# A four-layer graph network: 214 instead of 216 groups of tiles in each pass, and dense layers on pairs of node chunks

## What was changed

The number of groups becomes `NL` = 214, the smallest that covers `TMAX`; the loops end with a rest of 2 groups (of four) or 6 groups (of eight), and every semaphore value that counted `NG` groups counts `NL`. `FT` holds 128 partitions: even chunks lie on the lower 64, odd chunks on the upper 64, so that 7 units of two chunks replace 13 chunks. Weights and biases of the dense layers and `w_pq` are loaded twice, once for each half, which makes 18 more loads at the start. A chunk's matmul reads and writes the partitions of its half; ScalarE's activation and VectorE's residual add take a unit in one instruction; a layer's matmul waits for the unit that it reads. The transposes into `FT` become matmuls with the identity that write to the chunk's half. The second pass's edge loads no longer wait for the last residual.

```diff
 NG = TT // U
+NL = -(-TMAX // U)
+REST4, REST8 = NL - (NG // 4 - 1) * 4, NL - (NG // 8 - 1) * 8
 OFF = 4
...
 NCH = len(CHUNKS)
+UNITS = -(-NCH // 2)
 LH = D + NB5 + 1
...
         tail_cells = lambda slot: slot[:, 0:13 * P].rearrange("p (c x) -> p c x", c=13)
-        FT = [arena[0:D, n * NP:(n + 1) * NP] for n in range(3)]
+        FT = [arena[:, n * UNITS * CH * P:(n + 1) * UNITS * CH * P] for n in range(3)]
+        assert 3 * UNITS * CH * P <= 2 * NP
         edge = arena[:, 2 * NP:12 * CE + TT]
...
                 mlp_name[f"r{r}_{s}"] = (f"r{r}_W{s}", f"r{r}_b{s}")
-        w_mlp = {m: sb(f"w_{m}", [D, D]) for m in MLPS}
-        b_mlp = {m: sb(f"b_{m}", [D, 1]) for m in MLPS}
-        w_pq = sb("w_pq", [D, 2 * D])
+        w_mlp = {m: sb(f"w_{m}", [2 * D, D]) for m in MLPS}
+        b_mlp = {m: sb(f"b_{m}", [2 * D, 1]) for m in MLPS}
+        w_pq = sb("w_pq", [2 * D, 2 * D])
+
+        def unit(t, u):
+
+            if u < UNITS - 1:
+                return t[:, u * CH * P:(u + 1) * CH * P]
+            return t[0:D, u * CH * P:u * CH * P + CHUNKS[-1][1] * P]
+
+        def of_chunk(t, c, at=0):
+
+            return halves(t, c % 2)[:, at:at + CHUNKS[c][1] * P]
+
+        def feat(t, c):
+
+            return of_chunk(t, c, c // 2 * CH * P)
+
+        def chunks_upto(u):
+
+            return min(2 * u + 2, NCH)
         w_ew = sb("w_ew", [KA, HEADS + 2 * D])
...
                 if k:
-                    sp.wait_ge(f_res, NCH * 4)
-                    sp.wait_ge(l_msg, NG + OFF)
-                    sp.wait_ge(l_oht, NG + OFF)
+                    sp.wait_ge(l_msg, NL + OFF)
+                    sp.wait_ge(l_oht, NL + OFF)
                 for n in range(4):
                     load_edges(k, 0, n)
+
...
             def node_rows(k, i, n):
-                hold(pool, l_idx, i * 4 + (k * NG + n + 1))
+                hold(pool, l_idx, i * 4 + (k * NL + n + 1))
                 gathers(q_table[k], gat4, l_gat, n)
...
                     node_rows(k, 0, n)
-                with loop(pool, 1, NG // 4) as i:
+                with loop(pool, 1, NG // 4 - 1) as i:
                     for n in range(4):
                         node_rows(k, i, n)
+                for n in range(REST4):
+                    node_rows(k, NG // 4 - 1, n)
...
                 wn, bn = mlp_name[m]
-                load(w_mlp[m][:], a["L2_gnn_" + wn])
-                load(b_mlp[m][:], a["L2_gnn_" + bn].rearrange("(d o) -> d o", o=1))
-            load(w_pq[:, 0:D], a["L2_gnn_We"][0:D, :])
-            load(w_pq[:, D:2 * D], a["L2_gnn_We"][D:2 * D, :])
+                for n in range(2):
+                    load(halves(w_mlp[m], n), a["L2_gnn_" + wn])
+                    load(halves(b_mlp[m], n), a["L2_gnn_" + bn].rearrange("(d o) -> d o", o=1))
+            for n in range(2):
+                load(halves(w_pq, n)[:, 0:D], a["L2_gnn_We"][0:D, :])
+                load(halves(w_pq, n)[:, D:2 * D], a["L2_gnn_We"][D:2 * D, :])
             act.wait_ge(v_wz, 1)
...
                 act.wait_ge(n_tr, NCH * TR_L2 + c + 1)
-                act.copy(FT[0][:, c0_ * P:(c0_ + n) * P], bank[c % 2][0:D, 0:n * P]).then_inc(n_cp, 1)
+                act.copy(feat(FT[0], c), of_chunk(bank[c % 2], c)).then_inc(n_cp, 1)
             def layer_act(j, m, dst):
-                for c, (c0_, n) in enumerate(CHUNKS):
-                    act.wait_ge(f_mm, NCH * j + c + 1)
-                    act.activation(dst[:, c0_ * P:(c0_ + n) * P], bank[2 + c % 2][0:D, 0:n * P], ACT.Silu,
-                                   bias=b_mlp[m][:, 0:1]).then_inc(f_act, 1)
+                for u in range(UNITS):
+                    rows = slice(0, 2 * D if u < UNITS - 1 else D)
+                    act.wait_ge(f_mm, UNITS * j + u + 1)
+                    act.activation(unit(dst, u), bank[2 + (UNITS * j + u) % 2][rows, 0:unit(dst, u).shape[1]], ACT.Silu,
+                                   bias=b_mlp[m][rows, 0:1]).then_inc(f_act, 1)
             def propagate_act(k):
-                G = k * NG
+                G = k * NL
                 def distance(i, n):
-                    act.wait_ge(l_lo[n], i * (16 * SPLIT) + (k * (NG // 4) + 1) * 16 * SPLIT)
+                    act.wait_ge(l_lo[n], i * (16 * SPLIT) + (k * turns(n) + 1) * 16 * SPLIT)
                     act.activation(lo_bc[n], lo_bc[n], ACT.Abs, bias=neg_p[:, 0:1]).then_inc(l_abs, 1)
...
-            def transposes(tr, wait_h, src=h, width=D):
+            def transposes(tr, wait_h, src=h, width=D, spread=False):
...
                     for j in range(n):
-                        last = nc.tensor.transpose(bank[c % 2][0:width, j * P:(j + 1) * P], src[:, c0_ + j, :], ident[:])
+                        if spread:
+                            last = mm(halves(bank[c % 2], c % 2)[:, j * P:(j + 1) * P], src[:, c0_ + j, :], ident[:], start=True, stop=True)
+                        else:
+                            last = nc.tensor.transpose(bank[c % 2][0:width, j * P:(j + 1) * P], src[:, c0_ + j, :], ident[:])
                     last.then_inc(n_tr, 1)
...
-            chunk = transposes(TR_L2, 3)
+            chunk = transposes(TR_L2, 3, spread=True)
             for c in range(NCH):
...
             def layer_pe(j, m, src, ready, value):
-                pe.wait_ge(ready, value)
-                for c, (c0_, n) in enumerate(CHUNKS):
-                    if c >= 2:
-                        pe.wait_ge(f_act, NCH * j + c - 1)
-                    mm(bank[2 + c % 2][0:D, 0:n * P], w_mlp[m][:], src[:, c0_ * P:(c0_ + n) * P],
-                       start=True, stop=True).then_inc(f_mm, 1)
+                for u in range(UNITS):
+                    pe.wait_ge(ready, value(u))
+                    if UNITS * j + u >= 2:
+                        pe.wait_ge(f_act, UNITS * j + u - 1)
+                    for c in range(2 * u, chunks_upto(u)):
+                        last = mm(of_chunk(bank[2 + (UNITS * j + u) % 2], c), halves(w_mlp[m], c % 2), feat(src, c), start=True, stop=True)
+                    last.then_inc(f_mm, 1)
             def propagate(k):
-                G = k * NG
+                G = k * NL
...
             def ft(c, j):
-                return FT[1][:, (c * CH + j) * P:(c * CH + j + 1) * P]
-
-            layer_pe(0, "h", FT[0], n_cp, NCH * (TR_L2 + 1))
-            pe.wait_ge(f_act, NCH)
-            project(EV_PQ, ft, w_pq[:], 2 * D)
+                return feat(FT[1], c)[:, j * P:(j + 1) * P]
+
+            copied = lambda tr: lambda u: NCH * tr + chunks_upto(u)
+            units = lambda j: lambda u: UNITS * j + u + 1
+            pq = lambda c: halves(w_pq, c % 2)
+
+            layer_pe(0, "h", FT[0], n_cp, copied(TR_L2))
+            pe.wait_ge(f_act, UNITS)
+            project(EV_PQ, ft, pq, 2 * D)
             pe.wait_ge(n_ev, NCH * (EV_PQ + 1))
...
             propagate(0)
-            chunk = transposes(TR_MEAN, 4)
+            chunk = transposes(TR_MEAN, 4, spread=True)
             for c in range(NCH):
                 chunk(c)
-            layer_pe(1, "r1_1", FT[1], n_cp, NCH * (TR_MEAN + 1))
-            layer_pe(2, "r1_2", FT[2], f_act, NCH * 2)
-            layer_pe(3, "m", FT[1], f_res, NCH)
-            layer_pe(4, "r2_1", FT[1], f_res, NCH * 2)
-            layer_pe(5, "r2_2", FT[2], f_act, NCH * 5)
-            layer_pe(6, "r3_1", FT[1], f_res, NCH * 3)
-            layer_pe(7, "r3_2", FT[2], f_act, NCH * 7)
-            pe.wait_ge(f_res, NCH * 4)
-            project(EV_PQ + 1, ft, w_pq[:], 2 * D)
+            layer_pe(1, "r1_1", FT[1], n_cp, copied(TR_MEAN))
+            layer_pe(2, "r1_2", FT[2], f_act, units(1))
+            layer_pe(3, "m", FT[1], f_res, units(0))
+            layer_pe(4, "r2_1", FT[1], f_res, units(1))
+            layer_pe(5, "r2_2", FT[2], f_act, units(4))
+            layer_pe(6, "r3_1", FT[1], f_res, units(2))
+            layer_pe(7, "r3_2", FT[2], f_act, units(6))
+            pe.wait_ge(f_res, UNITS * 4)
+            project(EV_PQ + 1, ft, pq, 2 * D)
             for c, (c0_, n) in enumerate(CHUNKS):
...
                 for j in range(n):
-                    last = nc.tensor.transpose(bank[c % 2][:, j * D:(j + 1) * D], ft(c, j), ident[0:D, 0:D])
+                    o = c % 2 * D
+                    last = nc.tensor.transpose(bank[c % 2][:, j * D:(j + 1) * D], ft(c, j), ident[o:o + D, o:o + D])
                 last.then_inc(n_tr, 1)
...
                 if k:
-                    groups(1, NG // 4 - 1)
+                    groups(1, NG // 4 - 2)
                 else:
...
                     dve.wait_ge(d_tab[1], 16)
-                    groups(FB, NG // 4 - 1)
+                    groups(FB, NG // 4 - 2)
                 for n in range(4):
-                    group(NG // 4 - 1, n, more=False, last=n == 3)
-                gather_sums(NG // 4 - 1, 3)
+                    group(NG // 4 - 2, n, more=n < REST4)
+                for n in range(REST4):
+                    group(NG // 4 - 1, n, more=False, last=n == REST4 - 1)
```

(54 more changed lines are left out.)

## What the kernel has to compute

```python
h = jnp.maximum(_layernorm(x), 0.0)
# L2: _mlp1(x, W, b) = silu(x @ W + b);  _res(h, ..) = h + _mlp1(_mlp1(h, W1, b1), W2, b2)
def _propagate(h, edge_attr, edge_index, We, be, Wl):
    x_i = h[edge_index[0]]
    x_j = h[edge_index[1]]
    x_edge = jnp.concatenate([x_i, x_j, edge_attr], axis=-1)
    x_edge = _mlp1(x_edge, We, be)
    x_edge = edge_attr @ Wl * x_edge
    x_p = _seg_mean(x_edge, edge_index[0], h.shape[0])
    return x_p + h
res_h = nodes
h = _mlp1(nodes, Wh, bh)
h = _propagate(h, edge_attr, edge_index, We, be, Wl)
h = _res(h, r1_W1, r1_b1, r1_W2, r1_b2)
h = _mlp1(h, Wm, bm)
h = h + res_h
h = _res(h, r2_W1, r2_b1, r2_W2, r2_b2)
h = _res(h, r3_W1, r3_b1, r3_W2, r3_b2)
h = _propagate(h, edge_attr, edge_index, We, be, Wl)
# L3: attention over the same edges: scores, a segment maximum, a segment softmax, a segment sum
```

## Where the time went without the edit

| | before |
|---|---|
| median of 3 runs | 13,832.53 us (13,831.42 to 13,838.11) |
| profiled execution: its own time | 13,845.22 us |
| profiled execution: span | 13,843.5 us |
| GpSimd busy | 9,553.0 us (69%) |
| TensorE busy | 9,124.3 us (66%) |
| VectorE busy | 7,459.0 us (54%) |
| ScalarE busy | 3,827.0 us (28%) |
| chain that ended last: gathers of the passes (L793) | 24% of the span |
| dense layers between the passes | 8,871.1 to 9,015.3 us of the span |

### Profiler output for the unedited kernel

How to read it: one execution, slowest core, us unless ns; L and a number is a source line. 1 busy time by engine, 2 the same in 40 slices (tenths; PEclk the granted TensorE clock), 3 DMA queues, 4 the chain that set the end, 5 groups by cost and what they waited for, 6 DMA issues and landing times.

```text
span 13843.5 us, 199525 instructions
## 1 busy us (share of the span) xinstructions
PE 9124.3 (66%) x43992; PEld 6407.8 (46%) x43993; DVE 7459.0 (54%) x18791; ACT 3827.0 (28%) x8556; POOL 9553.0 (69%) x8478
## 2 busy tenths in 40 slices
PE   0266665776663679897666666766666656667676
PEld 0011112222111345554666666466666655666666
DVE  8876665777761220101343333333343348999998
ACT  0144445444410111111222222222222222333332
POOL 0168887888886766564777777467777757777774
PEclk9999999999996779898555555555555555665665
DMA  9942222222226999799644444244444438999996
GB/s 380 406 90 19 20 19 14 20 20 20 20 14 216 379 354 324 278 325 219 110 106 104 103 103 104 54 97 104 104 105 104 104 82 171 178 177 177 177 179 128
DMA packets 1476698, 1975.29 MB, mean 143 GB/s; under 512 B 1005691, under 2 KB 1023803, under 8 KB 1410045
## 3 DMA queue, kind: packets, MB, share of 16 engines
q1 hardware_dynamic: 744700, 1265.08, 34.4%
q0 software_dynamic: 454160, 346.91, 14.8%
q10 hardware_dynamic: 277362, 357.67, 8.1%
HBM read 1466.26 MB, written 503.63 MB: 142 GB/s over the span
## 4 chain that ended last, share of the span: by engine, by line
POOL 41%; issue 20%; DMA 13%; PE 11%; SPq 7%; DVE 6%; ACT 1%; DVEq 1%; POOLq 0%; ACTq 0%
POOL gat L793 24%; POOL adj L745 14%; DMA b_row<-acc 5%; PE bank L1230 4%; DMA adj<-put_n,put_at 4%; POOL rec_src L731 4%; SPq L684 3%; DMA arena<-adj 2%; SPq L691 2%; DMA rec_src<-pay,ring_i 2%; DVE arena L1585 1%; PE same L1374 1%; PE bank L1118 1%; SPq L679 1%; PE same L1165 1%
## 5 line engine op out<-in xcount | busy, mean ns | idle before, releaser
L793 POOL DMA_INDIRECT gat<-q_table,ring_i x3456 | 3482.4, 1008 | 1368.9 <-issue 1051.5
L745 POOL DMA_INDIRECT adj<-put_n,put_at x1632 | 2558.5, 1568 | 1276.2 <-DVE put_at L1669 660.1
L1396 PE MATMUL bank<-onehot_t,onehot 128*128 128x64 f32 x6912 | 1585.0, 424 | 1424.8 <-DVE acc L1887 973.6
L731 POOL DMA_INDIRECT rec_src<-pay,ring_i x1632 | 1740.1, 1066 | 866.9 <-issue 491.3
L1396 PEld LDWEIGHTS bank<-onehot_t,onehot 128*128 128x128 f32 x6912 | 1507.1, 331 | 1501.7 <-DVE acc L1887 850.9
L793 POOL DMA_INDIRECT arena<-h_table,ring_i x1728 | 1753.6, 1015 | 629.4 <-issue 503.3
L1300 PE MATMUL same<-onehot 32*128 32x512 f16 x3264 | 1680.0, 616 | 620.7 <-DVE onehot L1640 392.8
L1648 DVE TENSOR_SCALAR_CACHE_REDUCE onehot<-same 128x128 bf16<-128x128 f32 (+3 forms) x1632 | 1232.6, 755 | 867.0 <-PE same L1302 816.4
L1386 PE MATMUL bank<-hs,arena 128*128 x6912 | 1565.3, 422 | 89.7 <-ACT arena L1020 89.6
L1386 PEld LDWEIGHTS bank<-hs,arena 128*128 128x128 f32 x6912 | 1525.9, 334 | 92.8 <-issue 92.8
L902 ACT ACTIVATE arena<-iota_lo,arena 128x128 bf16<-128x128 f32 x3264 | 995.8, 387 | 1109.3 <-PE bank L1125 1009.2
(11 more groups left out here) (321 smaller groups left out, 13965.8 us busy)
## 6 DMA issues: line engine op xcount, KB each, us to landing
arena<-adj SPq DMA_DIRECT2D x240, 1280.0 KB
arena<-rec_src SPq DMA_DIRECT2D x3456, 69.0 KB
adj<-hs ACTq DMA_DIRECT2D x25, 6656.0 KB, 46.4
arena<-adj SPq DMA_DIRECT2D x60, 2560.0 KB, 18.1
rec_src<-pay ACTq DMA_DIRECT2D x1, 119232.0 KB, 332.3
arena<-lo_row SPq DMA_DIRECT2D x3456, 32.0 KB
hs<-b_row SPq DMA_DIRECT2D x432, 256.0 KB
acc<-b_row SPq DMA_DIRECT2D x432, 256.0 KB
```

The source lines that it names most:

```text
L731: nc.gpsimd.indirect_dma_start(rec_src, bass.IndirectOffsetOnAxis(ring_i[:, q, u:u + 1], 0), pay[:, q, u, :], None, bounds_check=SLOTS - 1 ...
L745: nc.gpsimd.indirect_dma_start(counts, bass.IndirectOffsetOnAxis(put_at[:, b // 3 % 4, c:c + 1], 0), put_n[:, b // 3 % 4, c:c + 1], None, ...
L793: nc.gpsimd.indirect_dma_start(rows[n][:, u, :], None, table, bass.IndirectOffsetOnAxis(ring_i[:, n, u:u + 1], 0)).then_inc(landed[n], 16)
L1396: last = mm(bank[6 + n % 2][:, u // 2 * D:(u // 2 + 1) * D], onehot[:, n % 2, u, :], msg[n % 2][:, u, :], start=u % 2 == 0, stop=u % 2 == 1)
```

## Forecast, written ahead of the run

It took GpSimd's never-idle gathers to bound the message passes, and seven dense layers to run with nothing beside them. 62 + 68 - 12 - 2 = 116 us gave 13,716 us, between 13,680 and 13,770 us.

## Timing with the edit

Change in run time: -1.3%.

| | before | after |
|---|---|---|
| median | 13,835.32 us (13,831.42 to 13,841.29, 4 runs) | 13,653.64 us (13,652.37 to 13,671.52, 4 runs) |
| ratio | | 0.9873, 95% interval 0.9858 to 0.9889 |
| profiled execution: its own time | 13,845.22 us | 13,652.75 us |
| profiled execution: span | 13,843.5 us | 13,651.0 us |

The kernel is 182 us faster, 66 us more than forecast, and outside the range that was given. The spans of the two profiled executions lie 192.5 us apart; the one of before was 10 us slower than its median.

A forecast was written before the change was run, and what follows sets the result against it.

The forecast's parts named there:

- The step that failed: Eight dense layers: about 166 us, pairs overlapping by 1.5 to 2, fall to 110 to 83 us; 68 us gain taken.
- Fewer groups: Three passes over the edges: 216 groups become 214 in each, six fewer at 10.4 us give back 62 us.
- Transposes: Spread transposes in two places become f32 matmuls, 98 records instead of 49 in each; 12 us lost in all.
- Weight loads: Start of the kernel: 18 more loads hold ScalarE's queue for 11 us, but the chain runs through VectorE; 2 us charged.
- The way to a slower kernel that was feared: Dense layers: quarter switches drain the array, 0.5 us on about 100; with transposes and loads about 13,850 us; slower 0.02.

## Afterwards

### Why the prediction was wrong in size

The direction was right, and the reason for the fewer groups too. The size was wrong, 116 us against 182 us.

The main cause of the measured outcome is the seven dense layers between the passes, which fell from 144.2 to 47.7 us, 96.5 of the 182 us. They gained in two ways. The two diagonal quarters of the array work side by side; and TensorE's clock stayed at full through all seven layers, where it had fallen to 0.50 in the second of them.

- **The step that failed.** The prediction divided the layers' 166 us (all eight) by an overlap factor between 1.5 and 2 and took 68 us of gain. It read the 22 us of a layer as a property of the layer, while half of it was the clock, and left the clock where it was. Measured, the seven layers gave 96.5 us and the eighth, with 20.1 us down to 7.8 us, 12.3 us: 109 us. With the factor of 1.84 that was measured, the prediction's own division gives 76 us; the other 33 us are the clock. The profile of before had the number that warns: the first of the seven layers ran at full clock and took 12 us, the other six took 22 us each.
- **What the clock is worth.** With the old layout on one quarter, the same 182 records, and only TensorE's pauses closed by two more PSUM banks and a start chunk by chunk, the clock stayed at 1.00 and the seven layers took 75.3 us, 69 us less than in the kernel before; the whole kernel was 69 us faster. That is more than the pauses themselves: at 0.50 TensorE was busy for 95% of the time. The other side: with the changed layout and every matmul waiting for the one before it, the clock fell to 0.50, the layers took 172.7 us, and the kernel was only 0.15% faster than before in spite of its fewer groups.
- **What the overlap is worth.** From 75.3 to 47.7 us, 28 us, lies what the changed layout adds at full clock. The factor in a layer is 1.84 (11.48 us for 26 records against 6.25 us), within the forecast's 1.5 to 2; against a layer with its pauses closed (10.5 us) it is 1.7. With matmuls added to every one of the old layers, the seven took 86.5 us where the added ones were on the idle quarter and 151.1 us on the same quarter, both at full clock: the overlap is shown by itself. How the 96.5 us divide depends on which of the two is counted first.
- **Why the clock held.** Two things held it, each shown by a run of its own on the old layers. One is a second matmul at the same time: with matmuls added on the idle quarter, a layer had the pauses of before (12.16 us, busy for 11.48 us) and kept full clock. The other is the absence of pauses, on one quarter alone: with the pauses closed the clock stayed at full too, so two quarters at work are not needed for it. The changed kernel is of the first kind. It did not close the pauses (TensorE was busy for 43.42 of 47.70 us, a smaller share than before), but its matmuls run two at a time, and without that overlap, in the run where each waits for the one before it, it lost the clock.
- **Fewer groups.** Forecast 62 us from 10.4 us a group; alone they gave 68 us, with an interval from 47 to 94 us. The term was right.
- **Transposes.** Forecast 12 us lost for both places. The rows behind that figure, 98 records in 21.3 us against 41 in 7.8 us, give 12 us for each place and 24 us for both, so the sum was wrong by its own rows. Measured 3.2 us in front of the seven layers (10.1 to 13.3 us) and 1.7 us in front of the eighth (8.4 us to 10.1 us), 5 us: the forecast priced them at half clock, while the clock rose during them, with a mean of 0.80 and 0.85. The two projections behind the layers, which the forecast left out, gave back 3 us each (21.3 to 18.2 us).
- **The eighth layer.** Its 12.3 us are in part luck of the trace. With the old code it took 12.3 us at full clock in three other executions, so that only 4.5 us are sure to be the new layout's; the eight old layers together took 164 and 166 us in two traces, which leaves the 109 us as they are.
- **Weight loads.** Forecast 2 us for 18 more loads. GpSimd's first scatter began at 612.1 us against 615.1 us before; nothing was lost.

With these the sum is 68 + 109 + 6 - 5 = 178 us for 182 us measured; the other 4 us are open, within the spread between executions. The way to a slower kernel that was feared, a drain of the array of some 0.5 us at each change of quarter (a price that no row carried), is not there: a real and an added matmul on two quarters start and end together.

### What to carry to other kernels

Read the granted clock of a stretch before scaling its time: a stage at 0.50 whose engine is nearly always busy, as these layers were, has nearly a factor of two in it. A change that closes TensorE's pauses, with another pair of PSUM banks and the next layer started on the first chunk that is ready, collected it here; so did a second matmul at the same time. It is worth trying to lay matmuls of 64 rows and 64 columns on both diagonal quarters of the array. Price the two apart, since here the cheap one of them, on the old layout, already gave 69 us.

### What the runs showed of the hardware

- The clock of a stage can turn on pauses that look harmless. In the kernel before TensorE was busy for 11.48 of the 12.2 us of the first layer at full clock, and the clock fell at the start of the next; with the pauses closed it stayed at full for all of the 75.3 us. The page "TensorE: Matmul & The Clock Gate" of the Trainium skill, section "Why this matters for your kernels", advises to leave no long idle gaps between bursts of matmuls, so that the throughput does not drop. These traces agree only in the direction: the pauses here were far shorter than the gaps of which the page warns, and the clock fell all the same, with pauses of 0.13 us behind every second chunk (the layer's matmuls start 0.86 and 0.99 us apart in turn) and of 0.6 to 1.3 us between layers.
- The busy share alone does not tell which way it goes: the changed kernel was busy for 6.24 of 6.7 us of a layer and held the clock, and so did the old layers with matmuls added on the idle quarter, at the very 11.48 of 12.16 us of the kernel before. In both, two records ran at a time. Which measure the chip takes was not settled.
- The same code does not lose the clock in the same place each time: the eighth layer took 20.1 us at a mean clock of 0.56 in one execution of the old layers and 12.3 us at full clock in three others, and the first of the seven 12.2 us at full clock in one and 20.3 us at mostly half clock in another.
- Once at half clock, the old layers stayed there with TensorE busy for 59.9 of 63 us, and did not climb back. The changed kernel with only its odd chunks waiting fell for one short dip and did.
- Added work can make a kernel faster: 182 more matmul records on an idle quarter took 68 us off.
- Two f32 matmuls on diagonal quarters run fully side by side, 0.59 us both, while a wait in front of every second one still left half of the overlap.
